# Products that nobody reads, issued ahead of TensorE's longer waits in layer 0

## The chip, the cores and the metric

The kernel runs on the 8 cores of one Trainium2 chip. Each core takes one of the 8 batch elements of the network's input (the last axis of every tile is the 512 tokens) and the cores exchange nothing. The metric is the device time of the slowest core in microseconds. A *span* is the time from the first to the last instruction of one core in the profiled execution.

## The reference

The network has four layers. Each layer normalizes its input and adds the results of two blocks that both read the same normalized tensor. The change touches layer 0, and of its two blocks only the second:

```python
x = L0_attn_input_embeds
xn = _layernorm(x, axis=-1)
x = x + _L0_attn_ref(xn, ...) + _L0_ffn_ref(xn, ...)

# _L0_ffn_ref: DEPTH = 2 of these, one after the other ("the local layers")
def _layer(x, wqkv, qs, ksc, wo, lg, lb, w1, b1, w2, b2):
    h = shift_token(x)
    q, k, v = jnp.split(h @ wqkv, 3, axis=-1)      # 8 heads of 64
    q = l2norm(q) * qs
    k = l2norm(k) * ksc
    q, k = rotary_xpos(q, k)
    o = local_attention(q, k, v)                   # windows of 64, each looks at itself and the one before
    x = x + o @ wo
    h = shift_token(x)
    h = layernorm(h) * lg + lb
    a, g = jnp.split(h @ w1 + b1, 2, axis=-1)
    return x + (a * gelu(g)) @ w2 + b2
```

`_L0_attn_ref` is an attention with 16 heads of 64 over the same 512 tokens, called the *global attention* below.

## The kernel before

Every tensor stands with 128 channels on the partitions and the 512 tokens along the free axis. In layer 0 each engine runs one program in which two streams are interleaved: the steps of the two local layers, one layer after the other, and the steps of the global attention. `share` decides which stream issues its next step, by fixed cost tables, when the kernel is built. On the chip the order of each engine's instructions is fixed, so a step of one stream that waits also holds back the other stream's steps behind it on the same engine.

The global attention shows up on TensorE (PE) as L562 (projections), L600 (scores), L588 (heads' outputs) and L613 (output projection). A local layer goes through these steps, in the names of the trace:

- **projections**: for each of 8 blocks of queries and keys, PE makes L828 and its rotated partner L842 from `h`, the shifted input; ScalarE squares the block; PE sums the squares (L836); VectorE (DVE) multiplies by the rotary tables (L1050, L1058) and clips the sum (L1042); GpSimd (POOL) adds the halves (L951) and takes the power -1/2 (L952).
- **keys' spread**: PE makes the values' projection (L866) and spreads each key's reciprocal norm over the partitions (L857). The first L866 waits until all 8 blocks have been added by POOL (`scaled_qk`).
- **units**: 16 units of two heads and 128 tokens. For each, PE makes the scores (L882), DVE scales, masks and takes the maximum (L1083, L1087), ScalarE exponentiates (L1001), DVE takes the reciprocal (L1091), POOL multiplies (L962), PE transposes (L907), ScalarE copies (L1010) and PE makes the output (L897, with a first L892). The units are three steps apart, so the first units find no earlier unit to overlap with.
- **output and norm**: PE makes the projection `wo` (L916); then the norm's mean (L237), variance (L244) and spread of the reciprocal deviation (L252), with DVE, ScalarE and POOL steps between them.
- **feed-forward**: L925, L929 and L936 on PE.

The second local layer starts from the first one's output: DVE shifts it into `h` (L735) and raises `hs_ready`.

Weights come in groups by DMA, at the kernel's start. The last group is called `later`; nothing in layer 0 read it before this change. The wait at the head of the keys' spread is this one:

```python
                if m == 0:
                    pe.wait_ge(self.scaled_qk, self.NQ)
                    pe.wait_ge(self.summed, self.NQ)
```

Of the kernel before, what the change touches and what calls it, by code (L numbers as in the profile page):

```python
# [23 lines left out]
T = 512  # L24
# [738 lines left out]
class LocalLayer:  # L763
# [50 lines left out]
    def tensor(self, pe):  # L814
        u, w, l = self.u, self.k.w, self.l
        bank = u.rows
        wq = w(f"qkv{l}")
        self.k.need(pe, "local")
        pe.wait_ge(self.hs_ready, 1)
        yield  # L820

        for j in range(self.NQ + 1):
# [5 lines left out]
            n = j - 1  # L829
# [9 lines left out]
            if j < self.NQ:  # L839
                if j:  # L840
                    pe.wait_ge(self.m_used, j)
                pe.matmul(bank[2], w(f"qkr{l}")[:, j * P:(j + 1) * P], u.hs[:, :],  # L842
                          start=True, stop=True).then_inc(self.m_ready, 1)
# [4 lines left out]
        for m in range(NT + 1):  # L848
            n = m - 1
            if n >= 0:  # L850
                pe.wait_ge(self.rn_ready, CL + n + 1)
                if n >= 2:
                    pe.wait_ge(self.qk_done, n - 1)
                for t in range(NT):
                    for j in range(self.GH):
                        lo, at = D_L * j, 2 * t + j
                        ins = pe.matmul(bank[n % 2][lo:lo + D_L, t * P:(t + 1) * P],  # L857
                                        self.rn[:, CL + n, at:at + 1].broadcast_to([P, D_L]), w("ident"), start=True, stop=True)
                ins.then_inc(self.spread_ready, 1)
            if m < NT:  # L860
                if m == 0:
                    pe.wait_ge(self.scaled_qk, self.NQ)
                    pe.wait_ge(self.summed, self.NQ)
                if m >= 2:
                    pe.wait_ge(self.v_copied, m - 1)
                pe.matmul(bank[2 + m % 2], u.hs[:, m * P:(m + 1) * P], wq[:, 2 * INNER:3 * INNER],  # L866
                          start=True, stop=True).then_inc(self.v_ready, 1)
            yield
# [3 lines left out]
        for i in range(self.NG + 5):  # L872
            if i < self.NG:
                c, t = divmod(i, NT)
                if i == 0:
                    pe.wait_ge(self.qk_done, CL)
                    pe.wait_ge(self.v_copied, NT)
                if i:
                    pe.wait_ge(self.masked, i)
                for j in range(self.GH):  # L880
                    lo = D_L * j
                    ins = pe.matmul(self.scores(j), u.q[lo:lo + D_L, c, t * P:(t + 1) * P],  # L882
                                    u.kk[lo:lo + D_L, c, t * P:t * P + KEYS], start=True, stop=True)
                ins.then_inc(self.sc_ready, 1)
            n = i - 3
            if 0 <= n < self.NG and n % NT:
# [11 lines left out]
                                        u.pt[:, j, 2 * P * m:2 * P * m + width], start=False, stop=(m == NT - 1))  # L898
                ins.then_inc(self.o_ready, 1)
            n = i - 2  # L900
            if 0 <= n < self.NG:
                pe.wait_ge(self.p_scaled, n + 1)
                if n:
                    pe.wait_ge(self.pt_copied, n)
                for j in range(self.GH):
                    for c in ((0, 1) if n % NT else (1,)):
                        ins = pe.transpose(bank[2][:, (2 * j + c) * P:(2 * j + c + 1) * P],  # L907
                                           u.pr[n % 2][:, j, c * P:(c + 1) * P], w("ident"))
                ins.then_inc(self.pt_ready, 1)
# [7 lines left out]
                            start=(c == 0), stop=(c == CL - 1))  # L917
        ins.then_inc(self.wo_ready, 1)
        yield
        yield from self.norm.tensor(pe)  # L920

        w1, w2 = w(f"w1{l}"), w(f"w2{l}")
        pe.wait_ge(self.norm.ready, self.norm.parts)
# [1802 lines left out]
class Net:  # L2726
# [6 lines left out]
    def hold(self, ctx, groups, pack, dt):  # L2733
# [3 lines left out]
        self.weights |= {name: held[:, lo:hi] for name, (lo, hi) in at.items()}  # L2737
        self.spans |= {group: (held, self.ins[pack], cut) for group, cut in spans.items()}

    def drop(self, *packs):  # L2740

        for groups in packs:
            for sizes in groups.values():
                for name in sizes:
                    del self.weights[name]
# [174 lines left out]
```

## Time and profile before

| | |
|---|---|
| median of 3 runs | 624.31 us (621.92 to 624.39) |
| profiled execution's own time | 627.08 us |
| span of its slowest core, core 4 | 625.3 us, mean granted TensorE clock 0.879 of full speed |
| spans of the other cores | 614.9 to 618.8 us, clock 0.886 to 0.895 |
| PE, DVE, ScalarE, POOL busy (core 4, whole span) | 84%, 72%, 49%, 44% |
| layer 0 | from the start to about 262 us of core 4's span |

The profiled execution lies 2.8 us above the median. Its own time is 1.8 us more than the slowest core's span. TensorE's granted clock is given as a share of full speed (2.4 GHz): 1.00 is that level and 0.50 is the other one, 1.2 GHz. Where a stretch has a mean between the two, the clock changed within it, or was reduced in the dense stretches of the later layers.

### The profile page before, as it was taken

To read this page: it belongs to the slowest core of one execution; us is meant where nothing else is said; L and a number is where in the kernel's file an instruction comes from. 1 tells how busy PE (TensorE), PEld (TensorE's weight loads), DVE (VectorE), ACT (ScalarE), POOL (GpSimd) and SP (SyncE) were. 2 spreads that over 40 slices of the span, in tenths; PEclk is the share of its full clock that TensorE was granted. 3 is DMA by queue.
4 is the path that set the end of the run, shared out by engine and by line. 5 is a ranking of instruction groups with operands and counts; after the bars stand their busy time and mean duration, and the time that the engine had idled before them with its cause. 6 is when DMAs were issued, how large, how long until landed. Compare 5 with 4: busy or idle time off the path is not lost. (4 is left out here: it accounts for less than half of the span.)

```text
span 625.3 us, 6645 instructions; the slowest of 8 cores (614.9 to 625.3 us)
## 1 busy us (share of the span) xinstructions
PE 526.6 (84%) x1787; PEld 252.8 (40%) x1792; DVE 452.5 (72%) x913; ACT 303.5 (49%) x645; POOL 274.3 (44%) x274
## 2 busy tenths in 40 slices
PE   3988787779688886788999999788889998698977
PEld 2554343325344433354444444343463243233432
DVE  3687798677768976445766564389827969999996
ACT  0799887253346864114213222123335868838440
POOL 0391345326944554000000000024134979989994
PEclk9998796799885978957988999799679889979989
DMA  8970003231132224140112100100031514241210
GB/s 230 356 250 1 0 19 61 48 60 27 34 68 50 36 46 73 25 189 1 50 50 91 61 0 1 29 6 2 0 135 29 155 56 128 59 135 68 67 51 17
DMA packets 44837, 43.22 MB, mean 69 GB/s; under 512 B 36184, under 2 KB 37472, under 8 KB 44032
## 3 DMA queue, kind: packets, MB, share of 16 engines
q1 hardware_dynamic: 44800, 42.79, 24.2%
q8 instruction: 15, 0.25, 0.2%
q14 instruction: 22, 0.18, 0.1%
HBM read 34.05 MB, written 0.34 MB: 55 GB/s over the span
## 5 line engine op out<-in xcount | busy, mean ns | idle before, releaser
L2411 DVE TENSOR_TENSOR_SCAN s_ss_st<-s_ss_da,s_banks 128x512 f32<-128x512 f32 x64 | 75.3, 1208 | 1.4 <-ACT s_ss_da L2334 0.4
L662 POOL TENSOR_SCALAR s_exps<-s_exps,s_inv 128x512 bf16<-128x512 bf16 x64 | 44.6, 704 | 51.9 <-DVE s_inv L719 51.9
L281 POOL TENSOR_TENSOR s_sc_n_rstd<-s_sc_n_var,held_pack 128x4 f32<-128x4 f32 x3 | 3.0, 1006 | 106.7 <-DVE s_sc_n_var L275 106.7
L962 POOL TENSOR_TENSOR s_loc_work<-s_loc_work,s_loc_tot 128x384 f32<-128x384 f32 x32 | 27.9, 873 | 48.1 <-DVE s_loc_tot L1091 48.1
L710 DVE TENSOR_SCALAR_CACHE_REDUCE s_scores<-s_att_s 128x512 bf16<-128x512 f32 x64 | 43.4, 677 | 4.7 <-POOL s_loc_k L951 2.3
L648 ACT ACTIVATE s_exps<-s_scores 128x512 bf16<-128x512 bf16 x64 | 39.8, 623 | 13.5 <-DVE s_scores L713 13.4
L1491 DVE TENSOR_TENSOR s_hid<-s_gate,s_u_ps 128x512 f32<-128x512 f32 x32 | 22.0, 686 | 32.8 <-PE s_u_ps L1410 29.7
L2599 PE MATMUL s_banks<-s_hid,s_experts 128*128 128x512 f32 x64 | 34.0, 658 | 13.4 <-DVE s_norm_sq L2661 13.4
L2479 POOL TENSOR_TENSOR s_ss_hc<-s_ss_st,s_ss_cs 128x512 f32<-128x512 f32 x32 | 40.6, 1267 | 8.3 <-DVE s_ss_st L2411 8.2
L2484 POOL TENSOR_TENSOR s_ss_hc<-s_ss_st,s_ss_cs 128x512 f32<-128x512 f32 x31 | 40.3, 1301 | 3.6 <-DVE s_ss_st L2411 3.6
L1437 ACT ACTIVATE s_gate<-s_g_ps 128x512 f32<-128x512 f32 x32 | 18.4, 595 | 42.1 <-PE s_g_ps L1378 39.2
L1378 PE MATMUL s_g_ps<-xn,s_experts 128*128 128x512 f32 x64 | 37.2, 669 | 0.0
L1410 PE MATMUL s_u_ps<-s_weighted_x,s_experts 128*128 128x512 f32 x64 | 36.4, 653 | 0.8 <-DVE s_weighted_x L1484 0.8
L2618 ACT ACTIVATE s_hid<-s_banks,held_pack 128x512 f32<-128x512 f32 x32 | 21.8, 687 | 29.2 <-PE s_banks L2588 29.2
L2206 PE MATMUL s_banks<-s_ss_hc,held_pack 128*128 128x512 f32 x64 | 35.9, 647 | 0.0
L2588 PE MATMUL s_banks<-xn,s_experts 128*128 128x512 f32 x64 | 31.8, 618 | 2.5 <-ACT s_hid L2618 2.5
L1416 PE MATMUL s_y_ps<-s_hid,s_experts 128*128 128x512 f32 x64 | 30.6, 623 | 0.0
L907 PE MATMUL s_loc_bank<-held_pack,s_loc_work 128*128 128x128 f32 x112 | 23.0, 331 | 8.2 <-POOL s_loc_work L962 7.8
L1001 ACT ACTIVATE s_loc_work<-s_loc_work,s_loc_nm 128x192 f32<-128x192 f32 x64 | 28.4, 448 | 2.4 <-DVE s_loc_nm L1087 2.1
L713 DVE TENSOR_SCALAR s_scores<-s_scores,s_top 128x512 bf16<-128x512 bf16 x64 | 27.0, 422 | 2.3
L952 POOL TENSOR_TENSOR s_loc_rn<-s_loc_ss,held_pack 128x8 f32<-128x8 f32 x16 | 27.9, 1746 | 0.0
L1083 DVE SCALAR_TENSOR_TENSOR s_loc_work<-s_loc_bank,s_loc_rn,held_pack_early 128x192 f32<-128x192 f32 x64 | 23.3, 405 | 5.5 <-PE s_loc_bank L882 5.3
(475 smaller groups left out, 1219.6 us busy)
## 6 DMA issues: line engine op xcount, KB each, us to landing
s_ss_cs<-held_c SPq DMA_DIRECT2D x32, 256.0 KB, 3.2
s_experts<-in_moe SPq DMA_DIRECT2D x8, 768.0 KB, 4.3
held_pack<-in_pack SPq DMA_DIRECT2D x1, 4947.5 KB, 40.6
s_experts<-in_moe SPq DMA_DIRECT2D x8, 512.0 KB, 5.2
held_pack_early<-in_pack_early SPq DMA_DIRECT2D x1, 3050.0 KB, 26.5
held_pack_early<-in_pack_early SPq DMA_DIRECT2D x1, 1357.0 KB, 8.8
held_packb<-in_packb SPq DMA_DIRECT2D x1, 1320.2 KB, 14.3
held_pack_early<-in_pack_early SPq DMA_DIRECT2D x1, 1024.0 KB, 16.7
```

The lines of the kernel that those rows point to most:

```text
L648: act.activation(self.ex[:, u % self.EXPS, :], self.sc[:, u % self.SCORES, :], ACT.Exp, accum_out=self.stat(self.tot, u)).then_inc(self.e_ ...
L662: pool.tensor_scalar(row, row, self.stat(self.inv, u), 1.0, ALU.mult, ALU.mult).then_inc(self.scaled, 1)
L710: dve.tensor_scalar(row, self.s_ps[u % self.BANKS][:, :], 1.0, MASKED, ALU.mult, ALU.max, accum_out=top).then_inc(self.s_copied, 1)
L1378: pe.matmul(self.g_ps[m % 2][:, :], self.ring[:, e % self.SLOTS, n * P:(n + 1) * P], self.k.xn[:, :], start=True, stop=True).then_inc(self ...
L1410: pe.matmul(self.u_ps[m % 2][:, :], self.ring[:, e % S, DFF + n * P:DFF + (n + 1) * P], self.xs[:, e, :], start=True, stop=True).then_inc( ...
L1416: ins = pe.matmul(self.y_ps[:, :], self.ring[:, e % S, 2 * DFF + c * P:2 * DFF + (c + 1) * P], self.hid[:, e % 2, c, :], start=(e == 0 and ...
L2206: pe.matmul(y, w("ident"), self.hc[:, j % self.HCS, 1, :], start=False, stop=(n == N_STATE - 1)).then_inc(self.ysum, 1)
L2411: dve.tensor_tensor_scan(self.st[:, r, c, way], self.da[:, u % self.DEEP, c, way], self.dbu[:, c, way], 0.0, ALU.mult, ALU.add).then_inc(s ...
L2479: pool.tensor_tensor(self.hc[:, h, 0, :], self.st[:, r, 0, :], row, ALU.mult).then_inc(self.hc0_out, 1)
L2484: pool.tensor_tensor(self.hc[:, h, 1, :], self.st[:, r, 1, :], row, ALU.mult).then_inc(self.hc1_out, 1)
L2588: pe.matmul(self.h_ps[m % 2], self.ring[:, e % S, n * P:(n + 1) * P], k.xn[:, :], start=True, stop=True).then_inc(self.h_in, 1)
L2599: ins = pe.matmul(self.y_ps, self.ring[:, e % S, DFF + c * P:DFF + (c + 1) * P], self.hid[:, e % self.PAIR, c, :], start=(c == 0), stop=(c ...
```

## The change

`tensor_awake` is a new helper that issues matrix products of the identity with a weight called `fin` (a part of the group `later`). They go into a PSUM bank that is free at that place, raise no semaphore, and nobody reads them. Twenty such fp32 products are issued in layer 0: nine in each local layer and two more in the second. They stand ahead of these waits of PE:

- **second layer's input**: 2 products of 512 columns ahead of `hs_ready` (second local layer only);
- **keys' spread**: 2 of 512 ahead of `scaled_qk`. So that bank 0 is free and `fin` is there, PE first waits for seven of the eight blocks (`t1_ready`, `sq_ready`) and for the group `later`;
- **first units**: one of 384 ahead of the scores of units 1 and 2, and one of 384 ahead of the first transpose;
- **norm**: one of 512 ahead of the mean, and one of 384 behind each of mean, variance and spread.

```diff
@@ LocalLayer.tensor
         self.k.need(pe, "local")
+        if self.before is not None:
+            self.k.tensor_awake(pe, bank[1], 2 * T)
         pe.wait_ge(self.hs_ready, 1)
...
                 if m == 0:
+                    pe.wait_ge(self.t1_ready, self.NQ - 1)
+                    pe.wait_ge(self.sq_ready, self.NQ - 1)
+                    self.k.need(pe, "later")
+                    self.k.tensor_awake(pe, bank[0], 2 * T)
                     pe.wait_ge(self.scaled_qk, self.NQ)
...
+                if i in (1, 2):
+                    self.k.tensor_awake(pe, bank[3], T * 3 // 4)
                 if i:
                     pe.wait_ge(self.masked, i)
...
             n = i - 2
+            if n == 0:
+                self.k.tensor_awake(pe, bank[3], T * 3 // 4)
             if 0 <= n < self.NG:
                 pe.wait_ge(self.p_scaled, n + 1)
...
-        yield from self.norm.tensor(pe)
+        self.k.tensor_awake(pe, bank[1], T)
+        for _ in self.norm.tensor(pe):
+            self.k.tensor_awake(pe, bank[1], T * 3 // 4)
+            yield
@@ Net
+    def tensor_awake(self, pe, bank, columns):
+
+        for lo in range(0, columns, T):
+            n = min(T, columns - lo)
+            pe.matmul(bank[:, 0:n], self.w("ident"), self.w("fin")[:, 0:n], start=True, stop=True)
```

No other engine's program changes, and on PE the order of all other instructions stays as it was. Two places on PE show where the new rows stand. In these listings a name such as `s_loc_bank<-held_pack` is the output and the inputs, and the new products are the rows of L2757. The kernel's lines below the first edit carry other numbers after the change: L866 became L872, L882 became L890, L857 became L859, L907 became L917.

PE at the second local layer's keys' spread and first units, before:

```order
L600 MATMUL s_att_s<-s_att_k,s_att_q 128x512 x2
L866 MATMUL s_loc_bank<-held_pack_early,h 128x512
L857 MATMUL s_loc_bank<-held_pack,s_loc_rn 64x128 x8
...
L857 MATMUL s_loc_bank<-held_pack,s_loc_rn 64x128 x8
L600 MATMUL s_att_s<-s_att_k,s_att_q 128x512 x2
L882 MATMUL s_loc_bank<-s_loc_k,s_loc_q 128x192 x6
L907 MATMUL s_loc_bank<-held_pack,s_loc_work 128x128 x2
```

The same place after:

```order
L600 MATMUL s_att_s<-s_att_k,s_att_q 128x512 x2
L2757 MATMUL s_loc_bank<-held_pack 128x512 x2
L872 MATMUL s_loc_bank<-held_pack_early,h 128x512
L859 MATMUL s_loc_bank<-held_pack,s_loc_rn 64x128 x8
...
L890 MATMUL s_loc_bank<-s_loc_k,s_loc_q 128x192 x2
L2757 MATMUL s_loc_bank<-held_pack 128x384
L890 MATMUL s_loc_bank<-s_loc_k,s_loc_q 128x192 x2
L2757 MATMUL s_loc_bank<-held_pack 128x384
L890 MATMUL s_loc_bank<-s_loc_k,s_loc_q 128x192 x2
L2757 MATMUL s_loc_bank<-held_pack 128x384
L917 MATMUL s_loc_bank<-held_pack,s_loc_work 128x128 x2
```

Two products of 512 columns came between the attention's scores and the first value projection, and one of 384 columns ahead of each of the second and third pair of scores and of the first transpose.

PE at the first local layer's norm, before:

```order
L916 MATMUL s_loc_bank<-s_loc_q,held_pack_early 128x512 x4
L588 MATMUL s_att_o<-s_probsT,s_att_v 64x512 x8
L237 MATMUL s_loc_bank<-h,held_pack 128x256 x2
L600 MATMUL s_att_s<-s_att_k,s_att_q 128x512 x2
L244 MATMUL s_loc_bank<-held_pack,s_loc_work 128x1 x4
```

The same place after, with the numbers of the banks:

```order
L588 MATMUL s1_att_o<-s1_probsT,s1_att_v 64x512 x8
L2757 MATMUL s1_loc_bank1<-held_pack 128x512
L237 MATMUL s1_loc_bank3<-h,held_pack 128x256
L237 MATMUL s1_loc_bank0<-h,held_pack 128x256
L2757 MATMUL s1_loc_bank1<-held_pack 128x384
L600 MATMUL s1_att_s1<-s1_att_k,s1_att_q 128x512
L600 MATMUL s1_att_s2<-s1_att_k,s1_att_q 128x512
L244 MATMUL s1_loc_bank3<-held_pack,s1_loc_work 128x1 x2
```

One product of 512 columns came ahead of the mean's products, and one of 384 columns between them and the attention's scores, which the variance's products stand behind.

## Rows read from the trace of the kernel before

**Rows 1.** Span and mean granted TensorE clock of single cores.
```profile
core 0: 615.2 us, clock 0.892
core 4: 625.3 us, clock 0.879
```

**Rows 2.** Windows of core 4: from:to, length, busy per engine, then PEclk, DMA share, GB/s.
```profile
40.00:262.00 222.00, 179.00 (x885) 88.17 (x886) 165.87 (x469) 134.23 (x371) 107.09 (x123) 0.84 0.21 43
...
45.00:48.00 3.00, 0.87 (x2) 0.39 (x3) 2.35 (x5) 3.00 (x7) 3.00 (x3) 1.00 0.00 0
48.20:51.60 3.40, 3.40 (x20) 1.72 (x17) 1.63 (x4) 3.40 (x7) 1.05 (x1) 0.50 0.00 0
...
65.30:72.10 6.80, 4.79 (x20) 2.43 (x18) 4.32 (x12) 5.84 (x20) 2.56 (x3) 0.50 0.00 0
...
150.00:160.00 10.00, 10.00 (x49) 5.27 (x48) 8.66 (x23) 3.62 (x9) 10.00 (x9) 1.00 0.20 42
...
188.20:201.80 13.60, 11.39 (x46) 5.89 (x47) 11.60 (x36) 8.61 (x31) 6.58 (x10) 0.50 0.27 55
...
310.00:320.00 10.00, 10.00 (x21) 4.20 (x20) 5.22 (x11) 1.79 (x3) 0.00 (x0) 0.84 0.17 47
```

**Rows 3.** Timeline of core 4, PE: start, length, operation, [idle before, releaser]; first local layer.
```profile
24.32 1.02 PE L828 MATMUL s_loc_bank<-h,held_pack_early 128*128 128x512 f32 x2
...
47.52 1.41 PE L866 MATMUL s_loc_bank<-held_pack_early,h 128*128 128x512 f32 x2 [1.73 <-POOL s_loc_k L951]
...
60.02 0.59 PE L882 MATMUL s_loc_bank<-s_loc_k,s_loc_q 64*128 64x192 f32 x4 [0.25 <-DVE s_loc_k L1067]
...
65.08 0.85 PE L882 MATMUL s_loc_bank<-s_loc_k,s_loc_q 64*128 64x192 f32 x4 [1.03 <-DVE s_loc_work L1083]
67.94 0.69 PE L907 MATMUL s_loc_bank<-held_pack,s_loc_work 128*128 128x128 f32 x2 [2.01 <-POOL s_loc_work L962]
...
107.37 6.52 PE L916 MATMUL s_loc_bank<-s_loc_q,held_pack_early 128*128 128x512 f32 x8
```

**Rows 4.** Timeline of core 7, PE, the same steps.
```profile
47.12 1.12 PE L866 MATMUL s_loc_bank<-held_pack_early,h 128*128 128x512 f32 x2 [1.46 <-POOL s_loc_k L951]
...
58.71 0.60 PE L882 MATMUL s_loc_bank<-s_loc_k,s_loc_q 64*128 64x192 f32 x4 [0.15 <-DVE s_loc_k L1067]
...
108.10 2.41 PE L916 MATMUL s_loc_bank<-s_loc_q,held_pack_early 128*128 128x512 f32 x5
```

**Rows 5.** Windows of core 7.
```profile
62.30:76.00 13.70, 11.04 (x39) 5.10 (x40) 8.32 (x23) 10.61 (x31) 4.43 (x4) 0.50 0.00 0
40.00:60.00 20.00, 16.43 (x112) 8.46 (x111) 14.80 (x33) 19.75 (x37) 8.52 (x6) 1.00 0.11 40
```

**Rows 6.** Timeline of core 4, PE: second local layer's input, keys' spread and first unit.
```profile
135.36 0.39 PE L600 MATMUL s_att_s<-s_att_k,s_att_q 64*128 64x512 bf16 x2
139.67 0.39 PE L600 MATMUL s_att_s<-s_att_k,s_att_q 64*128 64x512 bf16 x2 [3.92 <-DVE h L735]
...
141.50 1.92 PE L842 MATMUL s_loc_bank<-h,held_pack_early 128*128 128x512 f32 x2
...
172.20 2.07 PE L866 MATMUL s_loc_bank<-held_pack_early,h 128*128 128x512 f32 x2 [4.42 <-POOL s_loc_k L951]
...
186.49 0.51 PE L882 MATMUL s_loc_bank<-s_loc_k,s_loc_q 64*128 64x192 f32 x4
```

**Rows 7.** Timeline of core 4, POOL: the second local layer's first block.
```profile
146.08 1.26 POOL L951 TENSOR_TENSOR s_loc_q<-s_loc_work 128x512 f32<-128x512 f32 x1 [4.46 <-DVE s_loc_ss L1042]
```

**Rows 8.** Timeline of core 4, PE: the first local layer's norm and feed-forward.
```profile
117.32 1.05 PE L244 MATMUL s_loc_bank<-held_pack,s_loc_work 128*128 128x1 f32 x8 [0.21 <-ACT s_loc_work L262]
...
121.25 2.08 PE L252 MATMUL s_loc_bank<-held_pack,s_loc_norm_rstd 128*128 128x128 f32 x8 [1.17 <-POOL s_loc_norm_rstd L281]
...
124.29 4.04 PE L925 MATMUL s_loc_bank<-s_loc_work,held_pack_early 128*128 128x512 f32 x6 [0.42 <-DVE s_loc_work L295]
```

**Rows 9.** Timeline of core 0, PE: the second local layer's feed-forward.
```profile
247.39 2.84 PE L925 MATMUL s_loc_bank<-s_loc_work,held_pack_early 128*128 128x512 f32 x6 [0.91 <-DVE s_loc_work L295]
```

## The prediction

> **What bounds the kernel now.** I read the spans of all cores first. One core, core 4, is some 10 us behind core 0, and its mean granted clock is lower [rows 1]. So TensorE's clock is part of what sets the end. Next I read layer 0 in windows. From 40 to 262 us of core 4, PE is busy for 179.0 of 222 us, DVE for 165.9, and the granted clock has a mean of 0.84 [rows 2]. No engine fills the stretch. The layer is a chain over four engines, and PE is the one whose steps have two possible lengths. With levels of 1.00 and 0.50, a mean of 0.84 means that about 71 us of those 222 passed at 1.2 GHz ((1 - 0.84) x 2 x 222).
>
> The third view is the windows around PE's waits. The reader is to see a pattern in them: a stretch where PE idles at clock 1.00, then a stretch where it works at 0.50. From 45 to 48 us PE is busy for 0.87 of 3 us, and from 48.2 to 51.6 us it is busy throughout, at 0.50 [rows 2]. The same comes behind the first units (65.3 to 72.1 us at 0.50) and behind the second layer's first units (188.2 to 201.8 us at 0.50, with PE busy for 11.39 of 13.6 us) [rows 2]. The timeline names the waits: for POOL's last added block, 1.73 us in the first layer and 4.42 us in the second; for `hs_ready`, 3.92 us; at the first units 1.03 and 2.01 us; in the norm 1.17 and 0.42 us [rows 3, 6, 8]. These are the places of the twenty new products.
>
> **What the change costs.** An fp32 product of 512 columns takes 1.02 us at full clock and 1.92 us at half [rows 3, 6]. One of 384 is three quarters of that, 0.77 and 1.44 us. Of the twenty, 8 have 512 columns (the second layer's input 2, each spread 2, each norm 1) and 12 have 384 (each layer's first units 3 and norm 3): 8 x 1.02 + 12 x 0.77 = 17.4 us of PE at full clock, 32.6 us at half. Products in a row overlap by their tails, so these are upper bounds. What matters is what each stands beside:
> - Keys' spread: 2.0 us against waits of 1.73 and 4.42 us. Exposed 0.3 us at most in the first layer and nothing in the second. At half clock the first would be exposed by 2.1 us. The two added waits for seven of eight blocks end before the wait for all eight, by its nature; the wait for `later` has ended too, since the DMA share of 45 to 48 us is 0.00 [rows 2]. The first spread's products, queued behind, need no more than that.
> - Second layer's input: 2.0 us against 3.92 us, hidden.
> - First units: 0.77 us against 1.03 and 2.01 us [rows 3], hidden at full clock. At half clock 1.44 us exceeds the first by 0.4 us.
> - Norm: the first layer's variance (L244) began at 117.32 us after only 0.21 us of idle time [rows 8], so the 0.77 us product ahead of it makes it late by about 0.5 us. DVE's variance, POOL's power, the spread and L925 follow from it. The product behind the spread is followed by L925's wait of 0.42 us, which is mostly what remains of it if the spread gets shorter. I take 0.5 us for the first norm and 0.3 us for the second, between nothing (DVE is busy with attention softmax then) and 0.8 us.
>
> **What it gives.** If PE does not idle ahead of these places, the clock stays at 1.00 there. What that is worth is read from cores on which it did.
> - First spread: core 7 took 11.59 us from L866 to the first L882 (47.12 to 58.71), with the clock at 1.00 from 40 to 60 us [rows 4, 5]. Core 4 took 12.50 us (47.52 to 60.02) with 3.4 us at half clock in it [rows 2, 3]. Gain 0.9 us.
> - First units: from the first L882 to L916 core 7 took 49.39 us with 13.7 us at half clock, core 4 47.35 us with 6.8 us [rows 2 to 5]. So 6.9 us more at half clock cost 2.04 us, or 0.30 us for each. By this rate the 6.8 us of core 4 cost 2.0 us; as other engines become the bound when PE is fast, I take 1.7 us, between 1.0 and 2.0.
> - Second layer's first units: 13.6 us at half clock [rows 2], 4.0 us by the same rate. The last of that stretch may remain, and DVE is busy for 11.6 of the 13.6 us, so I take 2.5 us, between 1.0 and 4.0.
> - Second layer's input: L842 took 1.92 us instead of about 1.1, and the products around it likewise. POOL starts on the first block at 146.08 us after an idle time of 4.46 us that ended with DVE's sum [rows 6, 7], and POOL is then busy without a break (10.00 of 150 to 160 us [rows 2]) up to the wait at the keys' spread. So what the first two blocks gain, POOL starts earlier, and the spread too: two products at 0.9 us each, 1.8 us, between 0 and 2.1.
> - Second spread: from L866 to L882 core 4 took 14.29 us (172.20 to 186.49) [rows 6] where the first layer took 12.50, and 11.59 on core 7, for the same work with other attention steps between. I take 1.5 us, between 0.5 and 2.7.
> - Norm and feed-forward: L925 took 4.04 us on core 4 in the first layer, 2.84 us on core 0 in the second [rows 8, 9], a gain of 1.2 us. The spread's 2.08 us would be 1.0, but DVE's scaling behind it is spaced by its own work; I take nothing. In the second layer 0.5 us.
>
> Gains 0.9 + 1.7 + 2.5 + 1.8 + 1.5 + 1.2 + 0.5 = 10.1 us; costs 0.5 + 0.3 + 0.3 (first spread's excess) = 1.1 us. Net 9.0 us. The layers behind are not touched and start earlier by as much. The profiled execution (625.3 us of span, 1.8 us around it, 627.1 us) would become 618.1 us. The median before is 2.8 us lower, at 624.3 us, so 615.3 us is the forecast for the median. Core 4 was also unlucky at L916, 6.52 us for four products [rows 3], where core 0 needed 2.84 us for three at full clock [rows 9], so 3.8 us for four. No new product stands there, so this can fall either way for any core and belongs to the range.
>
> **A rule that speaks against it.** With PE busy throughout, the clock is 1.00 from 150 to 160 us, but has a mean of 0.84 from 310 to 320 us, in the dense products of the next layer [rows 2]. The Trainium skill, page "TensorE: Matmul & The Clock Gate", Part 1, says that a peak-current limiter takes all cores of a die to 13/16 of the clock once a third core runs dense matrix products, and holds it while the load lasts. By that rule more products in layer 0 could slow them all. No run here shows the rule at work in layer 0: PE is busy there without a break at full clock, and the new products fill idle time rather than lengthen that stretch. As a mechanism of this kernel: a clock of 0.84 through the 222 us would cost, by the rate of 0.30 us per us at half clock scaled by 0.16/0.50, 21 us, and give 636 us.
>
> **The rivals.**
> 1. *The clock falls all the same at about half of the places.* For it: PE still idles for up to 2.4 us ahead of the second spread (4.42 less 2.0) and 1.9 us ahead of the second layer's input, and waits of 1.03 and 0.42 us stood near stretches at half clock. Against it: PE's idle share of these stretches falls by half or more. Half of the gain and twice the cost: 5.0 - 2.2 = 2.8 us, so 621.5 us.
> 2. *PE was not on the path.* DVE is busy for 166 of 222 us, POOL without a break at 150 us, and both streams are tied by fixed orders, so shorter PE steps turn into longer PE waits. Against it: core 7's comparison above, where only the clock differed. It would leave the costs alone or a trifle of gain: 624 us.
> 3. *Slower: the products run at half clock and are exposed.* If the clock has fallen before PE reaches the new products, they cost 1.92 and 1.44 us. Exposed are then 2.1 us at the first spread, 0.4 us twice per layer at the first units (1.6 us), and 1.0 us at each norm (2.0 us): 5.7 us, so 630 us. It decides where PE gets to these places with the clock at half already; the windows before the spread and before the first units show 1.00, so for it the clock would have to fall earlier than it does now.
> 4. *The die's clock is reduced throughout*: 636 us, as above.
>
> **How the numbers follow.** Forecast, clock held at most places, 615.3 us: 0.66, own range 609 to 619.5 us. Rival 1: 0.16. Rival 2: 0.10. Rival 3: 0.06. Rival 4: 0.02. The sum with all low bounds (0.9 + 1.0 + 1.0 + 0 + 0.5 + 0.8 + 0 less 2 us) is 2.2 us, with all high bounds 12.5 us; the luck of the slowest core at L916 is up to 3 us more either way. The range is 608.5 to 622 us; below it lies a lucky forecast (0.04), above it rivals 2 to 4 (0.18, a part of rival 2 being inside). A measurement of this kernel tells about 0.5%, 3.1 us, from no change. Faster by more than that (under 621.2 us) takes the forecast, and rival 1 about half of the time: 0.75. Slower by more than that: rivals 3 and 4, and nothing else but a bad draw: 0.08. Within: the rest, 0.17.
>
> **What would show it.** In the profile after, the windows behind both spreads, both first units, the second layer's input and the norms should have a clock of 1.00, and the mean over layer 0 should rise from 0.84 to about 0.95. L866 to L882 of the first layer should take about 11.6 us, and of the second about 12.8 us. The first L842 of the second layer should take 1.1 us, and POOL's first L951 should start about 4.6 us after the scores that end the input's wait, against 6.4 us before (139.67 to 146.08) [rows 6, 7]. L925 should take 2.8 us in both layers. The variance of the first norm should come about 0.5 us later behind the mean. The layers behind layer 0 should take as long as before. It would be wrong if the clock stays up but the distances between these landmarks do not shrink (rival 2), if it falls within the new products (rival 3), or if the slowest core is set by luck in the stretches without new products, above all at L916.

## The result, and the profile after

| | before | after |
|---|---|---|
| median of 21 runs each | 623.69 us (615.61 to 625.54) | 615.84 us (612.30 to 650.25) |
| ratio | | 0.9876 [0.9852, 0.9899] |
| slowest core's span in the profiled execution | 625.3 us (core 4) | 611.5 us (core 5) |
| layer 0's end, mean of eight cores | 262.0 us | 256.1 us |
| rest of the span, mean of eight cores | 355.7 us | 354.2 us |

In 8 of the 21 runs after, one or more pairs of cores had mean clocks clearly below the others' (in the longest run cores 0 to 3, at 0.80 to 0.84), as in 8 of the 62 runs of the kernel before whose cores are on record; the ratio leaves such runs out, and whether the change makes them more frequent isn't shown.

Layer 0's end is here the start of the next layer's first product on PE, 266.5 us on core 4 before. The first view is again the spans of the cores, with their mean clocks:

```profile
core 3: 608.5 us, clock 0.924
core 4: 610.6 us, clock 0.916
core 5: 611.5 us, clock 0.916
```

No core is behind the others any more, and every clock is higher than before [rows 1]. The windows of core 4 come next. Their columns are the stretch, its length, busy time of PE, weight loads, DVE, ScalarE and POOL, then clock, DMA share and GB/s:

```profile
40.00:262.00 222.00, 184.86 (x942) 91.61 (x945) 171.27 (x482) 135.56 (x372) 108.22 (x124) 0.92 0.23 53
48.20:51.60 3.40, 3.35 (x31) 1.90 (x32) 2.57 (x6) 3.40 (x8) 0.45 (x1) 1.00 0.00 0
65.30:72.10 6.80, 5.33 (x23) 2.65 (x24) 5.30 (x15) 4.95 (x17) 3.27 (x4) 0.69 0.00 0
188.20:201.80 13.60, 11.75 (x82) 5.78 (x80) 12.66 (x40) 11.67 (x39) 7.73 (x11) 1.00 0.20 40
```

Set beside [rows 2], the clock stayed up behind the first spread and behind the second layer's first units. It still fell at the first layer's first units, and its mean over the 222 us is 0.92, where about 0.95 was foreseen. PE was busy for 184.9 us instead of 179.0, the opposite of what a lighter program would show. The timeline of core 4's PE gives the places themselves (start, length, line, tile, and idle time ahead with what ended it):

```profile
45.36 1.96 PE L2757 MATMUL s_loc_bank<-held_pack 128*128 128x512 f32 x4 [0.26 <-DMA held_pack<-in_pack]
47.15 1.02 PE L872 MATMUL s_loc_bank<-held_pack_early,h 128*128 128x512 f32 x2
58.15 0.60 PE L890 MATMUL s_loc_bank<-s_loc_k,s_loc_q 64*128 64x192 f32 x4
66.27 0.44 PE L917 MATMUL s_loc_bank<-held_pack,s_loc_work 128*128 128x128 f32 x2 [1.41 <-POOL s_loc_work L975]
68.17 1.12 PE L917 MATMUL s_loc_bank<-held_pack,s_loc_work 128*128 128x128 f32 x4 [0.50 <-POOL s_loc_work L975]
...
106.97 3.70 PE L926 MATMUL s_loc_bank<-s_loc_q,held_pack_early 128*128 128x512 f32 x8
121.03 2.84 PE L938 MATMUL s_loc_bank<-s_loc_work,held_pack_early 128*128 128x512 f32 x6 [0.70 <-DVE s_loc_work L295]
...
131.47 1.99 PE L2757 MATMUL s_loc_bank<-held_pack 128*128 128x512 f32 x4
135.42 0.39 PE L600 MATMUL s_att_s<-s_att_k,s_att_q 64*128 64x512 bf16 x2 [1.96 <-DVE h L735]
135.74 1.74 PE L830 MATMUL s_loc_bank<-h,held_pack_early 128*128 128x512 f32 x2
137.27 1.91 PE L844 MATMUL s_loc_bank<-h,held_pack_early 128*128 128x512 f32 x2
...
168.09 1.13 PE L872 MATMUL s_loc_bank<-held_pack_early,h 128*128 128x512 f32 x2 [0.86 <-POOL s_loc_k L964]
180.36 0.60 PE L890 MATMUL s_loc_bank<-s_loc_k,s_loc_q 64*128 64x192 f32 x4
```

Rows with x4 of 512 columns are two products. L872 is the old L866, L890 the old L882, L926 the old L916, L938 the old L925, L844 the old L842. The first projection takes 1.02 us and the feed-forward's first group 2.84 us [rows 3, 8]. But 1.96 us of idle time were left ahead of the second layer's input, and L830 and L844 behind it ran at the old 1.74 and 1.91 us.

One core is noisy, so I read the same starts on all eight cores. These are mean distances in us, with core 4's own behind:

| from, to (old line numbers) | before | after | change | core 4 |
|---|---|---|---|---|
| start to the first L866 | 47.6 | 49.2 | +1.6 | 47.5, 47.1 |
| to the first L882 | 12.5 | 11.0 | -1.5 | 12.5, 11.0 |
| to L916 | 47.8 | 47.4 | -0.4 | 47.4, 48.8 |
| to the norm's mean L237 | 6.1 | 6.4 | +0.3 | 8.3, 5.6 |
| to L925 | 8.6 | 8.5 | -0.1 | 8.6, 8.5 |
| to L936 | 9.0 | 7.4 | -1.6 | 8.3, 7.4 |
| to the second layer's first L828 | 7.4 | 7.3 | -0.1 | 7.4, 7.3 |
| to the second L866 | 32.6 | 31.9 | -0.7 | 32.2, 32.4 |
| to the second L882 | 13.3 | 12.9 | -0.4 | 14.3, 12.3 |
| to the second L916 | 48.6 | 45.4 | -3.2 | 49.5, 45.8 |
| to the second mean | 5.7 | 5.5 | -0.2 | 7.1, 5.5 |
| to the second L925 | 8.7 | 9.2 | +0.5 | 8.7, 9.0 |
| to the second L936 | 6.8 | 6.8 | 0 | 7.3, 6.8 |
| to layer 0's end | 7.4 | 7.4 | 0 | 7.4, 7.4 |
| time at half clock up to the end of layer 0 | 62.6 | 26.6 | -36.0 | 72, 27 |

### The profile page after: what moved, and what is told of

Its sections match the earlier page's. It is cut to its first block and busy times, and to the rows that moved or that the text cites. A ratio compares the mean times of both kernels' runs of the same rounds, so it can differ in the third digit from the quotient of the medians.

```text
span 611.5 us, 6731 instructions; the slowest of 8 cores (608.5 to 611.5 us)
## 1 busy us (share of the span) xinstructions
PE 524.9 (86%) x1832; PEld 252.3 (41%) x1832; DVE 453.1 (74%) x913; ACT 303.7 (50%) x645; POOL 274.4 (45%) x274
## 5 line engine op out<-in xcount | busy, mean ns | idle before, releaser
L1391 PE MATMUL s_g_ps<-xn,s_experts 128*128 128x512 f32 x64 | 35.4, 639 | 0.0
L1423 PE MATMUL s_u_ps<-s_weighted_x,s_experts 128*128 128x512 f32 x64 | 34.2, 616 | 0.8 <-DVE s_weighted_x L1497 0.8
L2601 PE MATMUL s_banks<-xn,s_experts 128*128 128x512 f32 x64 | 31.9, 618 | 2.5 <-ACT s_hid L2631 2.5
L1429 PE MATMUL s_y_ps<-s_hid,s_experts 128*128 128x512 f32 x64 | 28.8, 592 | 0.0
L917 PE MATMUL s_loc_bank<-held_pack,s_loc_work 128*128 128x128 f32 x112 | 20.5, 302 | 8.4 <-POOL s_loc_work L975 7.9
L2612 PEld LDWEIGHTS s_banks<-s_hid,s_experts 128*128 128x128 f32 x64 | 13.0, 209 | 31.8 <-issue 31.8
```

Of the source, the lines that this page charges most:

```text
L1391: pe.matmul(self.g_ps[m % 2][:, :], self.ring[:, e % self.SLOTS, n * P:(n + 1) * P], self.k.xn[:, :], start=True, stop=True).then_inc(self ...
L1423: pe.matmul(self.u_ps[m % 2][:, :], self.ring[:, e % S, DFF + n * P:DFF + (n + 1) * P], self.xs[:, e, :], start=True, stop=True).then_inc( ...
L1429: ins = pe.matmul(self.y_ps[:, :], self.ring[:, e % S, 2 * DFF + c * P:2 * DFF + (c + 1) * P], self.hid[:, e % 2, c, :], start=(e == 0 and ...
L2601: pe.matmul(self.h_ps[m % 2], self.ring[:, e % S, n * P:(n + 1) * P], k.xn[:, :], start=True, stop=True).then_inc(self.h_in, 1)
L2612: ins = pe.matmul(self.y_ps, self.ring[:, e % S, DFF + c * P:DFF + (c + 1) * P], self.hid[:, e % self.PAIR, c, :], start=(c == 0), stop=(c ...
```

## The experiments

Each edit is against the kernel after, unless it says otherwise. The ratio is always to the kernel before, run on the same chip. "End" is layer 0's end, mean of eight cores: 262.0 us before, 256.1 us after.

**1. Waits without products.** The body of the helper is gone, its waits stay. All of the reference is still computed, as in every experiment here.

```diff
     def tensor_awake(self, pe, bank, columns):
-        for lo in range(0, columns, T):
-            n = min(T, columns - lo)
-            pe.matmul(bank[:, 0:n], self.w("ident"), self.w("fin")[:, 0:n], start=True, stop=True)
+        return
```

> The change with its three added waits (seven of eight blocks, twice, and the group `later`) and without any of its products. Clock theory: nothing keeps TensorE awake, so the clock falls at the first spread, the first units, the norm and the second layer's units as in the kernel before, its mean over layer 0 stays at about 0.84, and the time is that of the kernel before, 0 to 1 us more where the wait for `later` ends late. Rival (the gain comes from the shifted order of events, not from the clock): the time is that of the changed kernel, about 616 us.

Measured: 625.2 us (12 runs), ratio 1.0041 [1.0004, 1.0077], end 263.2 us. The added waits give nothing; the interval lies just above 1, so they cost a little.

**2. Products of an eighth of the width.** All twenty stand, with 64 or 48 columns.

```diff
-            n = min(T, columns - lo)
+            n = min(T, columns - lo) // 8
```

> The change with the same twenty products, each an eighth as wide (64 and 48 columns), so that they are issued at the same places behind the same waits but occupy TensorE for an eighth of the time. Clock theory: the time depends on how long TensorE is occupied, so the clock falls at nearly all places as before and the ratio is 0.997 to 1.003. Rival (that something is issued, or the order, is enough): the ratio is that of the change, about 0.988.

Measured: 624.96 us (12 runs), ratio 1.0052 [1.002, 1.0083], end 263.7 us. Core 4, windows of layer 0 and behind the first spread, and PE's timeline there:

```profile
40.00:250.00 210.00, 173.54 (x896) 90.95 (x900) 164.43 (x468) 131.89 (x368) 107.47 (x123) 0.83 0.22 44
48.20:51.60 3.40, 3.40 (x10) 1.34 (x12) 2.17 (x6) 3.28 (x7) 1.64 (x1) 0.50 0.00 0
```

```profile
46.49 0.95 PE L2757 MATMUL s_loc_bank<-held_pack 128*128 128x64 f32 x4
48.10 2.08 PE L872 MATMUL s_loc_bank<-held_pack_early,h 128*128 128x512 f32 x2 [0.66 <-POOL s_loc_k L964]
```

An instruction in the wait isn't enough. The clock fell as before, and the first projection took 2.08 us. The ratio is a little above the 0.997 to 1.003 expected; the added waits stand there as in experiment 1. Together with experiment 1 this shows that the gain comes from the time that TensorE is occupied, with the clock that follows, and not from the waits or the order.

**3. The products read a weight that is there from the start.** The wait for `later` goes with it.

```diff
-                    self.k.need(pe, "later")
-            pe.matmul(bank[:, 0:n], self.w("ident"), self.w("fin")[:, 0:n], start=True, stop=True)
+            pe.matmul(bank[:, 0:n], self.w("ident"), self.w("qkv0")[:, 0:n], start=True, stop=True)
```

> The change, but its products read a weight of the first local layer that has long landed in place of `fin`, and the wait for the group `later` is gone. The profile of the changed kernel shows the first spread's products waiting up to 1.5 us for that DMA, and half clock within them on four of eight cores, so that the first L872 starts at 47.1 to 50.9 us. Theory (this wait is a cost that the prediction put at nothing): the first L872 starts at 47 to 48 us on all cores, the clock does not fall there, and the time is 1 to 2.5 us below the changed kernel's, a ratio to the kernel before of about 0.984 to 0.986. Rival (later waits absorb it): the start is earlier but the ratio stays at 0.9876.

Measured: 613.52 us (6 runs), ratio 0.9862 [0.9806, 0.9918], end 255.9 us. What it mends is to be seen on core 2, PE's timeline at the first spread, first of the kernel after, then of this one:

```profile
47.54 3.49 PE L2757 MATMUL s_loc_bank<-held_pack 128*128 128x512 f32 x4 [1.53 <-DMA held_pack<-in_pack]
50.87 1.02 PE L872 MATMUL s_loc_bank<-held_pack_early,h 128*128 128x512 f32 x2
```

```profile
44.39 1.88 PE L2756 MATMUL s_loc_bank<-held_pack_early,held_pack 128*128 128x512 f32 x4
46.37 1.13 PE L871 MATMUL s_loc_bank<-held_pack_early,h 128*128 128x512 f32 x2
```

After the change PE waits 1.53 us for the weight's DMA, and the two products then take 3.49 us instead of 1.88. The first projection moves from 50.87 to 46.37 us. In the mean of the cores it moves from 49.2 to 47.5 us. Yet the end gains only 0.2 us: L882 to L916 takes 48.0 instead of 47.4 us, and the step behind it 7.2 instead of 6.4 us. So the fault is shown, and its price in the end is not resolved.

**4. Four products ahead of the second layer's input.**

```diff
         if self.before is not None:
-            self.k.tensor_awake(pe, bank[1], 2 * T)
+            self.k.tensor_awake(pe, bank[1], 4 * T)
```

> The change with four products of 512 columns ahead of the second layer's input in place of two. In the changed kernel two leave 1.96 us idle there, and on seven of eight cores the clock falls just behind; the one core on which it stays up takes 30.8 us from the second layer's first projection to its keys' spread, the others 31.7 to 32.4 us. Theory (the prediction's 1.8 us failed here because the clock still fell): with four, 3.8 us against a wait of 3.9 us, the clock holds on all cores, that distance is 30.8 us everywhere, and the time is 1.0 to 1.5 us below the changed kernel's (ratio 0.985 to 0.986). Rival (the clock isn't what bounds this stretch): the clock holds and the distance stays at 32 us.

Measured: 612.66 us (6 runs), ratio 0.9856 [0.9804, 0.9908], end 253.9 us. Core 4, PE's timeline:

```profile
133.37 3.70 PE L2757 MATMUL s_loc_bank<-held_pack 128*128 128x512 f32 x8
137.32 0.39 PE L600 MATMUL s_att_s<-s_att_k,s_att_q 64*128 64x512 bf16 x2 [0.25 <-DVE h L735]
137.64 1.12 PE L830 MATMUL s_loc_bank<-h,held_pack_early 128*128 128x512 f32 x2
138.60 1.02 PE L844 MATMUL s_loc_bank<-h,held_pack_early 128*128 128x512 f32 x2
```

Four products fill the wait of 3.9 us to 0.25 us. L830 and L844 run at full clock, and from there to the second L866 it is 30.8 or 30.9 us on every core, against 31.9 us in the mean of the kernel after and 32.6 us before. That is the 1.8 us of the prediction. Of the 2.2 us by which the layer ends earlier, 1.2 us are the first spread's start (48.0 instead of 49.2 us), which this edit doesn't touch. Four products are enough here, but experiment 7 shows that more than two are not always needed.

**5. Without the products at the first units.** The six products of 384 columns ahead of the scores and of the first transpose are gone.

```diff
-                if i in (1, 2):
-                    self.k.tensor_awake(pe, bank[3], T * 3 // 4)
...
-            if n == 0:
-                self.k.tensor_awake(pe, bank[3], T * 3 // 4)
```

> The change without its six products at the first units (all others kept). In the changed kernel the second layer's units took 45.4 us from first scores to output projection, 48.6 before (means over the cores), the first layer's 47.4 after 47.8. Theory (the units' products are the largest gain, and it lies in the second layer): the second layer's units are back at 48.5 us, the first layer's at 47.3 to 49.4, and the time is 2.5 to 4 us above the changed kernel's, a ratio to the kernel before of 0.992 to 0.995. Rival (the units' stretch got shorter because the spread ahead of it left the clock up): the second layer's units stay at 45 to 46 us and the ratio at 0.988.

Measured: 619.25 us (12 runs), ratio 0.9965 [0.9918, 1.0013]. The ratio's interval lies above that of the kernel after (0.9852 to 0.9899), so these six products carry a part of the gain. In its profile cores 0 and 1 had a clock of 0.81 from 113 to 264 us, so I read the other six.

**6. Only those six products**, added to the kernel before and reading `qkv0`; the other fourteen and the waits are left out.

> The kernel before with only the six products at the first units (reading the weight that has long landed). If the groups add up, the second layer's units take 45.5 us in place of 48.6 and all else is as before, so that the ratio is 0.994 to 0.996. If a fall of the clock ahead of them (at the second spread, which has no products here) takes the gain away, they stay at 48 us and the ratio is 0.998 to 1.002.

Measured: 616.19 us (6 runs), ratio 0.9888 [0.9836, 0.9941], end 258.1 us. The window of the second layer's first units, core 4, of experiment 5 and then of experiment 6:

```profile
184.00:206.00 22.00, 19.36 (x110) 9.95 (x112) 19.49 (x62) 16.83 (x60) 11.93 (x16) 0.77 0.21 43
```

```profile
184.00:206.00 22.00, 18.31 (x121) 8.94 (x117) 20.69 (x65) 18.19 (x63) 12.36 (x16) 1.00 0.23 48
```

With the clock at 1.00 PE is busy for less of the time, and DVE and ScalarE get more done. L882 to L916 of the second layer takes 45.7 us with the six products alone and 48.2 to 48.4 us without them (48.6 before). So the largest single part of the gain in layer 0, about 3 us, is these products' in the second layer. The expectation of 0.994 to 0.996 was too small: the six products alone end the layer 3.9 us earlier, and the ratio comes close to that of all twenty. In the runs that it counts, the median of the slowest cores went from 620.8 to 613.0 us and that of all cores only from 612.9 to 611.2 us (more on this under the sum below).

**7. Without the norm's products.**

```diff
-        self.k.tensor_awake(pe, bank[1], T)
-        for _ in self.norm.tensor(pe):
-            self.k.tensor_awake(pe, bank[1], T * 3 // 4)
-            yield
+        yield from self.norm.tensor(pe)
```

> The change without its eight products at the norms (all others kept). Theory (the norm's products bring 1.6 us in the first layer's feed-forward, L938 to L949 7.4 us where it was 9.0, and 0.3 to 0.5 us of lateness in the second norm): the first feed-forward is back at 8.3 to 9.3 us, the variance begins 1.7 us behind the mean again in the first layer and 2.0 in the second, and the time is about 1 us above the changed kernel's, a ratio of 0.988 to 0.991. Rival (the lateness eats the gain): the ratio is 0.985 to 0.988, no worse than the change.

Measured: 615.86 us (13 runs), ratio 0.9916 [0.9875, 0.9957], end 257.1 us. Core 4, PE's timeline at the first layer's norm (the lines are L237, L244, L252, and L935 for the old L925):

```profile
114.13 2.08 PE L252 MATMUL s_loc_bank<-held_pack,s_loc_norm_rstd 128*128 128x128 f32 x8 [0.98 <-POOL s_loc_norm_rstd L281]
117.17 5.39 PE L935 MATMUL s_loc_bank<-s_loc_work,held_pack_early 128*128 128x512 f32 x6 [0.42 <-DVE s_loc_work L295]
```

L935 takes 5.39 us where the kernel after needs 2.84, and L925 to L936 takes 9.3 us in the mean of the cores instead of 7.4. In the second layer that distance stays near 7 us with and without the products. The ratio's interval overlaps that of the kernel after, so the end's 1.0 us is what supports the norm's share. It is a difference of two effects. The feed-forward loses 1.9 us, but the way from the second layer's first L828 to its L866 takes 30.8 us on all eight cores here, against 31.9 us after. Only two products stand ahead of that input, as in the kernel after. Core 4's PE:

```profile
133.34 0.39 PE L600 MATMUL s_att_s<-s_att_k,s_att_q 64*128 64x512 bf16 x2 [1.70 <-DVE h L735]
133.66 1.12 PE L830 MATMUL s_loc_bank<-h,held_pack_early 128*128 128x512 f32 x2
```

1.70 us of idle time were left, and yet L830 ran at full clock (1.12 us, where it took 1.74 us behind 1.96 us after the change). So the number of products alone does not decide whether the clock falls at this place; why it held here stays open.

**8. Experiments 3 and 4 together.**

> The two single edits together: the products read a weight that has long landed and the wait for `later` is gone, and four products of 512 columns stand ahead of the second layer's input. If the two gains add up (start of the first spread at 47.5 us on all cores in place of 49.2 us in the mean, input to spread 30.8 us in place of 31.9), layer 0 ends 2 to 3 us earlier than in the changed kernel and the ratio to the kernel before is 0.983 to 0.985. If other engines or the luck of the clock further back absorb it, the ratio is 0.986 to 0.988.

Measured: 613.47 us (6 runs), ratio 0.9898 [0.9834, 0.9961], end 253.9 us: no better than experiment 4 alone, where 0.983 to 0.985 was expected if the two gains add up.

**9, 10. More at the first layer's first units.** Experiment 8's kernel with twice the columns ahead of the first transpose and 256 more ahead of the second, both in the first layer only. The same kernel was run twice.

```diff
             if n == 0:
-                self.k.tensor_awake(pe, bank[3], T * 3 // 4)
+                self.k.tensor_awake(pe, bank[3], T * 3 // 2 if self.before is None else T * 3 // 4)
+            if n == 1 and self.before is None:
+                self.k.tensor_awake(pe, bank[3], T // 2)
```

> The two edits together and, in the first local layer, 768 columns in place of 384 ahead of the first transpose (1.41 us were left idle there) and 256 columns ahead of the second. In the changed kernel the clock fell within the first layer's first units on three of eight cores (from 68 to 71 us, for 6.8 us), and these took 48.8 us from the first scores to the output projection where cores 2, 3 and 7 took 45.0 to 45.8 us. Theory (the prediction's 1.7 us for the first layer's units was missed because the clock still fell later on): the clock stays up from the first spread to 85 us on all cores, the first layer's units take 45 to 47 us, and the ratio is 0.980 to 0.983. Rival: the clock falls at another place of the same units (around 88 us) and the distance stays at 47 to 49 us.

> The same kernel as in the run with more units' products, a second time. In its first profile two cores of one die had a granted clock of 0.81 from 110 to 264 us and ended layer 0 at 264 us, where the other six ended it at 249 to 254 us with a clock of 1.00. If the 0.81 is a recurring cost of this kernel (more products, fewer idle stretches), a pair of cores shows it again in layer 0, and the median stays near 615 us. If it was a chance of that execution, no core shows it in layer 0, all spans lie under 611 us and the fastest runs near 609 us.

Measured: 615.38 us (12 runs), ratio 0.994 [0.9893, 0.9988], the first time; 612.72 us (5 runs), ratio 0.986 [0.9809, 0.991], the second. L882 to L916 of the first layer takes 45.5 and 46.8 us, against 47.4 us after and 47.7 us in experiment 8. The ratio of 0.980 to 0.983 was missed both times, and in the second run the layer ended at 254.3 us, no earlier than in experiment 8 (253.9). The first profile held a surprise: cores 0 and 1 had a clock of 0.81 in layer 0. These are the window from 110 to 120 us of core 0 and core 2 in the first run, and of core 0 in the second:

```profile
110.00:120.00 10.00, 8.75 (x35) 4.97 (x35) 8.49 (x27) 4.35 (x12) 4.18 (x6) 0.81 0.27 54
```

```profile
110.00:120.00 10.00, 7.93 (x36) 4.38 (x36) 9.25 (x29) 4.83 (x13) 4.63 (x7) 1.00 0.32 66
```

```profile
110.00:120.00 10.00, 8.63 (x38) 4.79 (x34) 8.86 (x28) 4.35 (x12) 4.17 (x6) 0.87 0.32 64
```

In the first run it lasted from 110 to 264 us, and layer 0 ended at 264.5 and 263.4 us on these two cores and at 249.2 to 253.8 us on the six others. In the second run no core was at 0.81 in layer 0 (the 0.87 is from a stretch at 0.50), and the spans are 604.1 to 610.4 us. So the added products did not by themselves bring it on.

**11. Products between the last units too.** Experiment 9's kernel with 256 columns in each of the last four steps of the units, both layers. The products stand behind a wait for the last masked scores.

```diff
+            if i > self.NG:
+                pe.wait_ge(self.masked, self.NG)
+                self.k.tensor_awake(pe, bank[1], T // 2)
```

> The run with more units' products, and one product of 256 columns more ahead of each of the last four steps of each local layer's units. There the clock falls in every kernel so far (at 97 to 107 us and at 215 to 223 us) and the output projection L926 takes 3.7 to 6.5 us by whether it is up again. Theory (these falls are the rest of the loss): the clock stays up from the first spread to the second layer's end on most cores, L926 takes 3.7 us on all, and the layer ends 1 to 2 us earlier. Rival (as TensorE gets denser, the granted clock of 0.81 comes in layer 0): a pair or more of the cores show 0.81 for 100 us and more, and the median is 615 us or above.

Measured: 610.64 us (4 runs, 610.02 to 611.76), ratio 0.982 [0.977, 0.987], end 252.3 us, 15.5 us at half clock. It has the lowest median of all versions. L916 to the mean takes 5.5 or 5.6 us on all cores in both layers; it was up to 8.4 us on single cores after and up to 8.3 us before. The interval just overlaps that of the kernel after, and the end of layer 0 is 3.8 us earlier.

## Why the prediction was right, and where it was not

The forecast of 615.3 us stands against 615.84 us, and the drop of 9.0 us against 7.9 us between the medians. The mechanism is shown by experiments 1 and 2: the time falls only where TensorE is occupied in the waits and its clock stays up. Rival 2 falls: with fewer microseconds at half clock the distances shrank. Rival 3 falls in general, but is true at one place (below). Rival 1 holds in part: the clock still fell at some of the places, but the time at half clock in layer 0 went from 62.6 to 26.6 us. Step by step:

- **First spread, 0.9 us.** It gained 1.5 us. But on the side of the cost the step "the wait for `later` has ended too" was wrong. It was read from core 4 alone, whose DMA share is 0.00 from 45 to 48 us [rows 2]. On six of the eight cores PE waited 0.2 to 1.53 us for the weight. On four of them the two products then ran at half clock (3.4 to 3.6 us), which is rival 3's mechanism. The first projection began 1.6 us later in the mean, where 0.3 us was foreseen. Spread and cost together came out at nothing, instead of 0.6 us of gain.
- **First units, 1.7 us.** 0.4 us was gained. The clock still fell there or some 20 us later on six cores, in part as rival 1 has it: on cores 0, 4 and 6 for 6.8 us near 70 us, and they took 48.8 or 48.9 us; cores 2, 3 and 7 took 45.0 to 45.8 us, more than the gain foreseen. PE still idled 1.41 and 0.50 us ahead of the second and third transposes on core 4. "The clock held at most places" failed here. In experiments 9 to 11, with more products, the distance was 45.5 to 46.8 us. But the waits don't decide alone. Core 2 after the change had the same two, and its clock stayed at 1.00 from 60 to 80 us:

```profile
69.78 0.44 PE L917 MATMUL s_loc_bank<-held_pack,s_loc_work 128*128 128x128 f32 x2 [1.42 <-POOL s_loc_work L975]
71.67 0.66 PE L917 MATMUL s_loc_bank<-held_pack,s_loc_work 128*128 128x128 f32 x4 [0.50 <-POOL s_loc_work L975]
```

- **Second layer's first units, 2.5 us.** 3.2 us was gained. Without these products 48.3 us came back, and with them alone it was 45.7 us (experiments 5 and 6), so about 2.9 us are theirs.
- **Second layer's input, 1.8 us.** 0.7 us was gained. I took the wait for covered because 2.0 us stood beside 3.92 us, and held the remaining 1.9 us against the forecast only in rival 1. The clock fell on seven of eight cores. On core 5, where it held, the distance was 30.8 us, and with four products it was that on all. POOL's first block came 6.43 us after the scores (135.42 to 141.85), not 4.6 us. So the size was right, and the step that failed is that 1.9 us of remaining idle time leave the clock up. In experiment 7 it did stay up behind 1.5 to 1.7 us, so how much of the wait must be filled isn't settled.
- **Second spread, 1.5 us.** 0.4 us in the mean. The term was sized on core 4, whose 14.3 us was an exception among 13.0 to 13.2 us. Core 4 itself gained 2.0 us.
- **Norm and feed-forward.** L925 to L936 gained 1.6 us in the first layer (1.2 foreseen) and nothing in the second (0.5 foreseen), as L925 was at full clock there on seven of eight cores before. The costs of 0.5 and 0.3 us came out as -0.1 and +0.5 us from the mean to L925. In the first layer the variance was 0.3 us later and the spread behind it 0.4 us closer, so the delay did not go on to L925.
- **The rate.** 0.30 us for each us at half clock came from one pair of cores and one stretch, and its reading left out a second fall of the clock ahead of L916 (from 99.4 us on core 4, from 99.9 us on core 7). With it core 7 had 5.7 us more at half clock, not 6.9, and the rate would have been 0.36. Over the layer 36.0 us less at half clock gave 5.9 us, so 0.16 us for each: what one stretch shows does not hold for all.
- **The sum.** The steps of layer 0 add up to 5.9 us in the mean of the cores and to 11.7 us on core 4. Of the latter, 4.3 us are the stretches behind L916 (8.3 to 5.6 and 7.1 to 5.5 us), the stretches at which the prediction named luck. The remaining 7.4 us are what its 9.0 us stand against. In the mean of the cores the spans of the two profiles differ by 7.4 us, the layer's 5.9 us and about 1.5 us behind it, which no step of the prediction holds. In the profile before, cores 4 to 7 were at 0.81 for 30 us in two stretches between 304 and 350 us, cores 0 to 3 for 9 to 18 us in the whole span, and no core was after. This is core 7 in such a stretch, before and then after:

```profile
326.00:341.00 15.00, 15.00 (x29) 6.13 (x28) 12.10 (x22) 1.93 (x5) 0.00 (x0) 0.81 0.20 54
```

```profile
322.00:337.00 15.00, 14.22 (x34) 6.19 (x33) 11.96 (x19) 2.80 (x5) 0.00 (x0) 1.00 0.17 52
```

Whether the change has a part in that isn't known; one profile of each can't tell. The metric is the slowest core, and there the record has something that neither the prediction nor the means above hold. In 40 of the 55 runs of the kernel before whose cores are on record and that a ratio counts, the slowest core was more than 4.5 us behind the median of its eight; of the kernel after it was so in 2 of 13. The typical core went from about 613 to 610.2 us, the slowest from about 620 to 613.2 us (not measured side by side). On one chip, experiment 3 has 608.5 us for the typical core and 611.5 us for the slowest, against 613.0 and 620.0 us before. So about half of the gain in the metric is that single cores no longer fall behind. In the profile before, core 4 did so within layer 0, which ended about 5 us later than on the other seven. The prediction took core 4's excess for luck that goes either way; it stood in most runs before and went with the change.

So the forecast came close to the median partly by luck: gains that were too large offset what was not foreseen, the time behind layer 0 and the slowest core's smaller lag.

- **Rival 4.** A clock of 0.81 in layer 0 did appear, in single executions: in the profiles of experiments 5 and 9, on cores 0 and 1. There layer 0 ended about 12 us later on these two cores than on the other six in experiment 9, and 9 us later in experiment 5.
## What to carry to other kernels

Where a chain over several engines keeps TensorE waiting one or two microseconds at a time and the profile shows half clock behind the waits, fill the waits with products of full width that nobody reads, and try to fill them nearly whole: two products in a wait of 3.9 us gave 0.7 us, four gave 1.8 us, though in one version two gave as much. Look at every core afterwards, as behind the same waits the clock stayed up on one core and fell on another. Let such a product read only what has been there for long, and check that on every core, since one core's DMA share said nothing of the other seven. Size each step from the mean of all cores, and then look in many runs at how far the slowest core is behind the typical one: here about half of the gain was in that distance, and one profile doesn't show it.

## What the runs showed of the hardware that was not expected

- Twenty instructions in the waits changed nothing at an eighth of the width (clock 0.83 over core 4's layer 0, 0.84 before); at full width it was 0.94 over the same 210 us.
- On core 4 the clock fell behind waits of 1.41 and 0.50 us, with products between them (0.69 from 65.3 to 72.1 us); on core 2 it stayed at 1.00 behind 1.42 and 0.50 us.
- With 1.96 us of idle time left ahead of the second layer's input the clock fell on seven of eight cores; with 1.5 to 1.7 us left (experiment 7) it fell on none.
- The reduced clock of 0.81 came in layer 0 to one pair of cores (0 and 1, not 2 and 3), for over 150 us in one execution, and to no core in layer 0 of another execution of the same kernel.
